# The maximum of a later input block moves from step 2 to step 1 of a block, its scales from step 3 to step 2

### What does this kernel compute?

```python
# layer 0: x (64,128,512), h0 = cond_1024 (64,512), Wx, Wh (512,2048)
xz = jnp.einsum('ntd,dk->ntk', x, Wx) + b
def step(carry, xz_t):
    prev_h, prev_c = carry
    z = xz_t + prev_h @ Wh
    ai, af, ao, ag = jnp.split(z, 4, axis=1)
    i, f, o, g = sigmoid(ai), sigmoid(af), sigmoid(ao), jnp.tanh(ag)
    next_c = f * prev_c + i * g
    next_h = o * jnp.tanh(next_c)
    return ((next_h, next_c), next_h)
x = x + hs_of_layer_0
# layer 1: Wx, Wh (512,512), h0 = cond_1024
h_next = jnp.tanh(x_t @ Wx + b + h_prev @ Wh)
x = x + hs_of_layer_1
```

### What does the change do?

At the end of step s = 0 instead of s = 1 VectorE takes the row maxima of x of block b + 2; at the end of s = 1 instead of s = 2 it makes the scales and the unscale factor from them. The sums of x (`sums_of_x`) stay in step s = 2.

```diff
                     if k.load_x and not k.prologue:
-                        if s == 1:
+                        if s == 0:
 
                             dve.wait_ge(x_all_maxed, k.b + 2)
                             max_of_x(k.b + 2)
-                        if s == 2:
+                        if s == 1:
                             scales_of_block(k.b + 2)
                             unscale_of_x(k.b + 2)
```

### What did one profiled run look like?

The page is one execution under the profiler, slowest core; times in us unless marked ns, Lnnn a source line. Parts: engine busy times, 40 slices in busy tenths (PEclk is TensorE's granted clock), DMA queues, the critical chain, the costliest instruction groups (busy, mean ns, idle before and its releaser), DMA issues.

```text
span 1753.6 us, 70861 instructions
## 1 busy us (share of the span) xinstructions
PE 1664.9 (95%) x32336; PEld 1624.5 (93%) x32336; DVE 1406.8 (80%) x2952; ACT 861.9 (49%) x2116; POOL 20.0 (1%) x42
## 2 busy tenths in 40 slices
PE   4899999999999999999999999999999999999997
PEld 3788899999999999999999999999999999999996
DVE  7877787888788888778888788888778788878877
ACT  3544444545444545444555445555454455454453
POOL 0000000000000000000000000000000000000000
PEclk9999999999999999999999999999999999999999
DMA  6102100000000000000000000000000000000000
GB/s 248 56 14 74 38 15 26 27 26 27 8 21 26 27 26 27 3 27 27 26 27 27 3 27 27 27 26 23 7 27 27 26 27 15 15 27 27 14 15 26
DMA packets 17261, 52.92 MB, mean 30 GB/s; under 512 B 1472, under 2 KB 1600, under 8 KB 16960
## 3 DMA queue, kind: packets, MB, share of 16 engines
q1 hardware_dynamic: 16816, 48.25, 7.6%
q10 hardware_dynamic: 144, 0.13, 0.0%
HBM read 31.60 MB, written 16.78 MB: 28 GB/s over the span
## 4 chain that ended last, share of the span: by engine, by line
DVE 64%; ACT 19%; issue 10%; PE 6%; DMA 0%; DVEq 0%; POOL 0%; ACTq 0%; POOLq 0%
DVE z_ig L831 5%; DVE z_fo L831 5%; DVE z_fo L828 5%; DVE z_ig L828 5%; ACT y_hi L615 3%; DVE rnn_z L828 3%; DVE h_scaled L902 3%; DVE cell L895 3%; DVE z_fo L893 3%; ACT tanh_cell L603 3%; ACT z_ig L578 3%; ACT z_fo L591 3%; DVE h_parts L907 3%; DVE arena L957 2%; DVE arena L912 2%
## 5 line engine op out<-in xcount | busy, mean ns | idle before, releaser
L1079 PE MATMUL ps_ig<-h_parts,wh_hi 128*128 128x128 f16 x3072 | 357.3, 220 | 20.0 <-DVE xz_even L823 6.7
L1079 PE MATMUL ps_fo<-h_parts,wh_hi 128*128 128x128 f16 x3072 | 354.6, 220 | 0.2 <-DVE wh_lo L702 0.2
L1080 PE MATMUL ps_ig<-h_parts,wh_lo 128*128 128x64 f16 x3072 | 352.7, 193 | 0.0
L1080 PE MATMUL ps_fo<-h_parts,wh_lo 128*128 128x64 f16 x3072 | 351.1, 193 | 0.0
L1079 PEld LDWEIGHTS ps_ig<-h_parts,wh_hi 128*128 128x128 f16 x3072 | 287.3, 98 | 25.6 <-DVE xz_even L823 8.8
L1079 PEld LDWEIGHTS ps_fo<-h_parts,wh_hi 128*128 128x128 f16 x3072 | 287.7, 98 | 0.4 <-DVE wh_lo L702 0.4
L1080 PEld LDWEIGHTS ps_ig<-h_parts,wh_lo 128*128 128x128 f16 x3072 | 274.2, 98 | 0.0
L1080 PEld LDWEIGHTS ps_fo<-h_parts,wh_lo 128*128 128x128 f16 x3072 | 273.7, 98 | 0.0
L1083 PE MATMUL ps_ig<-h_parts,wh_hi 128*128 128x128 f16 x1024 | 225.7, 220 | 0.0
L1083 PE MATMUL ps_fo<-h_parts,wh_hi 128*128 128x128 f16 x1024 | 225.3, 220 | 0.0
L536 ACT ACTIVATE rnn_z<-rnn_z 128x256 f32<-128x256 f32 x128 | 53.4, 417 | 302.5 <-DVE rnn_z L831 302.5
(11 more groups left out here) (164 smaller groups left out, 5616.7 us busy)
## 6 DMA issues: line engine op xcount, KB each, us to landing
xT<-in_x SPq DMA_DIRECT2D x32, 512.0 KB, 3.5
out<-arena SPq DMA_DIRECT2D x32, 512.0 KB, 2.8
arena<-in_Wx SPq DMA_DIRECT2D x5, 1024.0 KB, 8.6
arena<-in_Wh SPq DMA_DIRECT2D x5, 1024.0 KB, 14.0
spare<-in_Wx SPq DMA_DIRECT2D x8, 512.0 KB, 5.5
spare<-in_h ACTq DMA_DIRECT2D x1, 128.0 KB, 4.2
bias<-in_biases SPq DMA_DIRECT2D x1, 10.0 KB, 11.7
```

Source lines behind the costliest of these rows:

```text
L1079: nc.tensor.matmul(whole, hi, both, start=(k == 0), stop=False)
L1080: nc.tensor.matmul(first, lo, upper, start=False, stop=False)
```

### How long did it take before?

| what | value |
|---|---|
| median of 3 runs | 1754.47 us |
| the profiled execution's own time | 1755.39 us |
| span of its profile | 1753.6 us |
| TensorE matmul busy | 1664.9 us (95%) |
| VectorE busy | 1406.8 us (80%) |
| ScalarE busy | 861.9 us (49%) |
| GpSimd busy | 20.0 us (1%) |
| granted TensorE clock | 0.998 |
| chain that ended last, by engine | DVE 64%, ACT 19%, issue 10%, PE 6% |

### Faster or slower?

New time over old: 1.0019, so close to no change.

The changed kernel took 1758.21 us (median of 14 runs, 1757.08 to 1758.85) against 1754.53 us of the kernel before (14 runs, 1753.9 to 1755.82). The ratio is 1.0019 with a 95% interval of 1.0011 to 1.0027: slower, by 1.9 to 4.7 us.

A forecast was written before the change was run, and what follows sets the result against it. VectorE was taken to set the pace in the steady blocks; a loop through TensorE, ScalarE and VectorE lengthened by about 26 blocks x 0.42 us = 11 us over the kernel before (1754.53 us) gave 1765 us, range 1755 to 1770.

The forecast's parts named there:

- VectorE's work is the same: Whole kernel: the change adds and removes no work; on VectorE alone the move is neutral over a block.
- the scales pass the point where TensorE is released in step 2: VectorE's step 2, up to the cell releasing TensorE's ps_diff product, comes 0.94 us later, so TensorE enters step 3 later.
- TensorE's wait in step 0: Start of step 0: TensorE's 0.5 us wait for VectorE's last sum swallows part of the 0.94 us, leaving about 0.44 us.
- the rest holds up y in step 0: Step 0, steady blocks: later second-layer input chunks make the high part of y, which VectorE awaits, slip about 0.4 us.
- the maximum's own move is neutral in the steady blocks: On VectorE alone, step 0 gets the maximum's 1.13 us and step 1 loses 1.13 us: neutral over a block.
- the term for the steady blocks: The loop TensorE, ScalarE, VectorE lengthens in every steady block: about 26 blocks x 0.42 us = 11 us.
- there is no slack where ScalarE reads the fourth chunk: Step 0: ScalarE idles for the last chunk, reads it at 915.85 and goes straight on to y_hi at 916.51.
- The other side: Slack hides TensorE's delay; maximum fills step 0's ScalarE round trips, 0.2 us in 26 blocks: 1749 us; faster, chance 0.1.

### Why was the prediction right in direction and wrong in size?

**The main cause.** The scales, 0.94 us of VectorE's work, stand behind step 1 instead of step 2, and so ahead of work that TensorE waits for. The profiled executions differ by 2.9 us, and three places hold them.
- In every steady block, TensorE's second-layer input chunks come later against VectorE, and ScalarE reads the fourth chunk before it makes the high part of y, which VectorE awaits. This costs 0.07 us a block (52.82 us from one block's end to the next before, 52.89 after), 1.62 us from the end of block 0 to the end of block 29.
- In block 0 TensorE waits for the state of the LSTM in step 2 itself, and that state comes 0.93 us later, once.
- In block 30 TensorE has no pause that takes up its lateness, and the block takes 0.28 us more.

With the high part of y made ahead of that read, the steady blocks of the changed kernel took 52.82 us again. With block 0 in its old order besides, the kernel took 1755.23 us against 1754.90 us of the kernel before beside it, a ratio of 1.0001 (0.9992 to 1.001).

**What was right.** The prediction said that VectorE's work is the same, that the scales pass the point where TensorE is released in step 2, that TensorE's wait in step 0 takes up part of the 0.94 us, and that the rest holds up y in step 0. Each step shows. VectorE's stretch from the low part of y in step 0 to the cell of step 2 grew from 22.90 us (864.24 to 887.14) to 23.84 us (866.05 to 889.89), by 0.94 us. TensorE's wait for VectorE's last sum in step 0 (0.5 us a block before) is gone. VectorE's wait for the high part of y grew by 0.07 us. That the maximum's own move is neutral in the steady blocks held too: moved alone, it left them at 52.82 us.

**The step that failed** is the term for the steady blocks: what is left of the 0.94 us and lengthens each block was put at 0.42 us, 11 us in all; it measured 0.07 us. The forecast rise was 10.5 us, the measured one 3.7 us. The term is a small difference of larger ones, and two of those were read too small.
- The wait of TensorE in step 0 was taken as 0.5 us. It gave back 0.64 us: the stretch from the product that waits in step 2 to the chunks fell from 20.93 to 20.29 us. The wait's row counts idle time from the modelled end of the last product; counted from start to start, TensorE stood 0.70 us there, 0.64 us more than the 0.06 us after which the next product follows there without a wait.
- The prediction said that there is no slack where ScalarE reads the fourth chunk and goes on to the high part of y. That was wrong. The read's row ends at 915.85 + 0.56 = 916.41 us, 0.10 us ahead of the next instruction's start, but ScalarE starts the next instruction 0.46 us after the start of such a read and not 0.56 us (917.95 to 918.41 after the change). The high part of y could have started at 916.31 us, and stood at 916.51 because it waited for VectorE's y: 0.20 us of slack. The Trainium skill, in "Perfetto Trace Analysis", section "DVE / Act Engine Instruction (TENSOR_ADD, Activation, etc)", says that the profile's end of an instruction is the acknowledged write, and that the next one may begin its prefetch before that; these two rows agree, with 0.56 us of duration and 0.46 us from start to start.

So 0.94 - 0.64 - 0.20 = 0.10 us were left, near the 0.07 us measured. The slack was used up by then: when another 1.46 us of VectorE's work (the sums of x) moved the same way, each steady block grew by the whole 1.46 us, to 54.35 us.

**What the sum left out.** It has no term for block 0 (0.93 us) and none for block 30 (0.28 us). Together they are 1.2 of the 2.9 us by which the two profiles differ, so part of what brought the time above that of the kernel before was not in the forecast; the steady blocks alone would have made it 1.6 us slower.

**The other side.** The prediction's way to a faster kernel was that the maximum would fill VectorE's round trips to ScalarE in step 0. That did not happen: with the maximum alone moved, the steady blocks kept their 52.82 us. The reverse was seen in blocks 1 and 2: there the maximum had covered a wait of 0.56 us for ScalarE behind step 1, and without it the two blocks took 1.3 us more. In the changed kernel the scales cover that wait.

### What carries over to other kernels?

- On an engine that runs its instructions in order, moved work need not be neutral, though the engine's own list stays as long. Here 0.94 us that passed a point at which TensorE is released cost time, and the maximum, which passed none in the steady blocks, was free there but uncovered a wait in blocks 1 and 2. Find these points, and sum each loop between the engines: the move, less every wait that can shrink.
- Where a forecast is a difference of tenths, take slack from start to start and not from the ends of rows: here ScalarE's next instruction started 0.46 us after one whose row lasts 0.56 us, and a wait of TensorE recorded as 0.47 us gave back 0.64 us.
- Look at the first and last blocks by themselves: they can wait for other things than the steady ones, as blocks 0 and 30 did here. Slack that swallowed one move is gone for the next: the first 0.94 us cost 0.07 us a block, the next 1.46 us cost all of it.

### What did the runs show that was not expected?

With the sums of x moved as well, TensorE's clock fell in five blocks (3, 9, 15, 20 and 26); the granted clock of these is 0.97, that of all others from block 1 on 1.00. Block 9, from its start at 546.37 us to its end at 602.05 us, took 55.68 us and not 54.36. The windows of that run around step 2 of that block (busy time and count of PE, PEld, DVE, ACT and POOL, then the granted clock of TensorE, DMA share, GB/s):

```profile
580.00:584.00 4.00, 3.27 (x67) 3.12 (x64) 2.69 (x5) 1.77 (x6) 0.00 (x0) 1.00 0.00 0
584.00:587.00 3.00, 1.16 (x12) 1.17 (x13) 1.86 (x5) 2.70 (x8) 0.00 (x0) 0.71 0.02 5
587.50:590.50 3.00, 3.00 (x59) 3.00 (x57) 2.20 (x5) 1.94 (x6) 0.00 (x0) 0.81 0.01 3
591.00:594.00 3.00, 3.00 (x74) 3.00 (x72) 2.35 (x4) 0.72 (x2) 0.00 (x0) 1.00 0.02 5
```

TensorE's timeline has its pause there:

```profile
585.84 0.29 PE L1091 MATMUL ps_diff<-x_hi,wx_hi 128*128 128x128 f16 x1 [2.56 <-ACT xz_even L445]
```

The granted clock is full before and after and means 0.71 and 0.81 in the two windows between: for part of them TensorE ran at the lower of its two levels, 1.2 GHz. As the clock fell, TensorE stood in its pause of 2.56 us; as it rose again, TensorE had been busy without a break. All five falls came in such a pause. A pause of that length comes in every steady block of this run; why the clock fell in these five and not in the others, no run here shows. One fall in a steady block cost 1.3 to 1.4 us (55.68 - 54.36 in block 9). The four in blocks 9 to 26 make 5.5 us; block 3 took 2.1 us more than in the changed kernel, by the shift and its own fall, and block 30 0.9 us more. Together that is 8.5 us, about the 8 us by which this run exceeded its expectation. The Trainium skill, in "TensorE: Matmul & The Clock Gate", section "HAM oscillation — how this bites in real kernels", describes kernels whose waits take the clock down over and over; this run agrees in kind, with five falls, but here the same wait took the clock down in some blocks only. In the kernel before and in the changed one, with pauses of 0.8 and 1.1 us, the profile shows no such fall in the steady blocks.
